# Moving the zero write, the spread of output tiles, the row writes and the split of the last sums in an eight-core attention and expert kernel

**Profile.** One profiled execution on the slowest core, in us unless ns is written; L12 is line 12 of the kernel. 1 busy time (PEld: TensorE's weight loads), 2 busy tenths in 40 slices (PEclk: granted clock), 3 DMA queues, 4 the chain that ended last, 5 costly groups with the idle time before them and its releaser, 6 DMA issues.

```text
span 558.8 us, 8024 instructions; the slowest of 8 cores (538.8 to 558.8 us)
## 1 busy us (share of the span) xinstructions
PE 419.1 (75%) x2186; PEld 200.4 (36%) x2186; DVE 251.0 (45%) x472; ACT 206.9 (37%) x351; POOL 123.7 (22%) x184
## 2 busy tenths in 40 slices
PE   1799999999000499999695479969799999960184
PEld 0245555555000155555352244423233444420010
DVE  1266766774000367667764342501132105377742
ACT  1244554454100155674243253202222323634444
POOL 9950000006000001101158500160000004233340
PEclk9999999999655599999797887997899999995575
DMA  7999999908999217256357986793665569987675
GB/s 101 158 171 166 160 157 186 148 2 168 234 216 276 75 67 168 79 131 114 57 147 163 203 265 122 167 275 94 133 130 135 115 152 244 182 239 256 191 218 232
DMA packets 77112, 90.75 MB, mean 162 GB/s; under 512 B 45704, under 2 KB 47752, under 8 KB 77072
## 3 DMA queue, kind: packets, MB, share of 16 engines
q0 software_dynamic: 21888, 46.18, 44.9%
q1 hardware_dynamic: 49536, 28.86, 22.0%
q10 hardware_dynamic: 5648, 15.21, 7.4%
HBM read 75.58 MB, written 33.82 MB: 196 GB/s over the span
## 4 chain that ended last, share of the span: by engine, by line
PE 54%; DMA 12%; DVE 11%; another core or an unknown queue 9%; issue 6%; POOL 5%; ACT 2%; DVEq 0%; ACTq 0%; SPq 0%; POOLq 0%
PE psP L314 23%; PE pr L391 21%; PE psY L335 5%; DMA W<-xh 4%; DMA xs_d<-X,slot 3%; POOL xs_d L227 3%; DMA out<-z 2%; DMA xsT<-xs_d 2%; DVE z L725 2%; DVE z L720 2%; DVE bns L561 1%; DVE bns L562 1%; POOL W L216 1%; POOL W L207 1%
## 5 line engine op out<-in xcount | busy, mean ns | idle before, releaser
L314 PE MATMUL psP<-W 128*128 128x384 bf16 (+1 forms) x960 | 176.7, 345 | 22.0 <-DMA W<-wp 11.6
L391 PE MATMUL pr<-W,xsT 128*128 x624 | 145.9, 392 | 12.5 <-DMA xsT<-xs_d 6.6
L314 PEld LDWEIGHTS psP<-W 128*128 128x128 bf16 x960 | 93.7, 99 | 99.8 <-issue 32.9
L391 PEld LDWEIGHTS pr<-W,xsT 128*128 128x128 bf16 x624 | 61.6, 100 | 93.9 <-issue 29.9
L216 POOL DMA_DIRECT2D W<-we x64 | 34.4, 682 | 229.8 <-PE psP L314 229.8
L848 ACT CAST yb<-pr 128x1024 bf16<-128x1024 f32 x39 | 39.3, 1011 | 104.2 <-PE pr L391 84.2
L335 PE MATMUL psY<-wob,X 128*128 128x512 bf16 x160 | 38.8, 398 | 48.9 <-DVE xr L529 48.9
L529 DVE TENSOR_TENSOR kv<-psP,vb 128x384 f32<-128x384 f32 (+1 forms) x40 | 23.4, 584 | 73.5 <-DMA xs_d<-X 48.6
L820 ACT ACTIVATE th<-psP 128x384 f32<-128x384 f32 (+1 forms) x40 | 20.5, 512 | 95.7 <-PE psP L314 93.9
L290 POOL DMA_INDIRECT g1b<-ys_d,slot x16 | 15.3, 955 | 134.9 <-DMA ys_d<-yb 84.5
L827 ACT ACTIVATE lnv<-mv,eps 128x1 f32<-128x1 f32 x32 | 9.4, 295 | 95.0 <-DVE neg L525 91.4
(11 more groups left out here) (138 smaller groups left out, 370.7 us busy)
## 6 DMA issues: line engine op xcount, KB each, us to landing
W<-we POOLq DMA_DIRECT2D x64, 256.0 KB, 31.9
ys_d<-yb SPq DMA_DIRECT2D x39, 256.0 KB
xr<-xt SPq DMA_DIRECT2D x16, 512.0 KB, 6.0
out<-z ACTq DMA_DIRECT2D x16, 512.0 KB
xs_d<-X ACTq DMA_DIRECT2D x1, 6656.0 KB, 55.0
W<-wp POOLq DMA_DIRECT2D x24, 256.0 KB, 29.8
W<-xh POOLq DMA_DIRECT2D x16, 192.0 KB, 36.4
wob<-wo POOLq DMA_DIRECT2D x1, 2048.0 KB, 55.0
```

The lines of the kernel that those rows point to most:

```text
L314: ins = t.matmul(psP[n % 4][:, 0:CHUNKS[c][1] * 128], wcol(ec, kind, dc), xcol(c, dc), start=(dc == 0), stop=(dc == DC - 1))
L391: ins = t.matmul(ps[:, h * 512:(h + 1) * 512], xsT[j % NX][:, dc * 128:(dc + 1) * 128], W[dc][:, bass.ds(col + 512 if h else col, 512)], s ...
```

**Starting point.**

| what | before |
|---|---|
| time, median of 3 runs | 562.2 us (558.24 to 565.66) |
| time of the profiled execution | 560.52 us |
| its span on the slowest core, and of all cores | 558.8 us; 538.8 to 558.8 us |
| TensorE busy | 419.1 us (75%) |
| VectorE busy | 251.0 us (45%) |
| ScalarE busy | 206.9 us (37%) |
| GpSimd busy | 123.7 us (22%) |
| the chain that ended last, by engine | PE 54%, DMA 12%, DVE 11%, another core or an unknown queue 9%, issue 6%, POOL 5% |
| DMA busy share in tenths, slices of 14 us from 0 to 182 us | 7 9 9 9 9 9 9 9 0 8 9 9 9 |
| busy from 185 to 233 us (48 us) | TensorE 43.06 us, VectorE 31.26 us |
| last sums on TensorE | 3.9 us a tile; the chain waits 4.11 and 5.50 us for two gathers |

**Reference program.**

```python
# attention part, per sequence; then x = layernorm(x + attention)
k = x @ Wk.T;  v = x @ Wv.T;  r = sigmoid(x @ Wr.T)
decay = exp(-exp(time_decay));  eu = exp(time_first);  kv = k * v
def step(state, kv_t):
    return (decay * state + kv_t, state + eu * kv_t)   # carries state, emits wkv_t
x = layernorm(x + (r * wkv) @ Wo.T)

# expert part; then x = layernorm(x + experts)
router_weights = softmax(x @ W_router.T + b_router)     # 8 experts
topk_w, topk_idx = top_k(router_weights, 2)             # all other weights are 0
expert_out[e] = x @ W_experts[e].T + b_experts[e]
x = layernorm(x + sum over e of expert_out[e] * weight[e])
```

**Modification.** The zero write is issued by ScalarE after unit 8 of the first pass and no longer after the 25th unit. The first ten output tiles go into seven units of the second pass by the list MIX, one or two in each, and the router's steps follow two units later; ranking comes within unit 12 of the second pass. GpSimd writes the rows of tiles 0 to 7 between the loads of expert blocks, starting before the last units, and those of tiles 8 and 9 behind the last unit, with the second half of expert 7 after them. Eight tiles are combined on VectorE, five of whose buffers are no longer shared, and eight are summed on TensorE; the gathers of tiles 10 to 15 go into the places of expert weights and wait for no earlier sum. SyncE and no longer ScalarE issues the output stores, and the stores of tiles 8 to 15 count on one semaphore.

```diff
...
 NE = 8
 TT = 16
 TA = 10
+ND = 8
 CHUNKS = ((0, 4), (4, 3), (7, 3), (10, 3), (13, 3))
 FIRST = [(c, ec) for ec in range(DC) for c in range(3)]
 SECOND = [(c, ec) for ec in range(DC) for c in (3, 4)]
...
 NF = len(FIRST)
 NU = len(UNITS)
 NX = 5
+MIX = ((0,), (1, 2), (3,), (4, 5), (6,), (7, 8), (9,))
 TB = TT - TA
 EARLY = 13
 NT = 39
...
 
-            o = (i - TA) * 1024 + k * 128
+            o = (i - ND) * 256 + k * 128
             return X1[:, o:o + 128]
+
+        def gplace(i, k):
+
+            if i < TA:
+                return (g1b, g2b)[k][i % 2][:, :]
+            return W[i - TA][:, k * 1024:(k + 1) * 1024]
+
+        def zplace(i):
+
+            if i >= ND:
+                return W[i - ND][:, 4096:6144].bitcast(F32)
+            if i in (4, 6):
+                return X1[:, (i - 2) * 1024:i * 1024].bitcast(F32)
+            return z[(0, 1, 2, 0, None, 1, None, 2)[i]][:, :]
 
         block = outer.enter_context(nc.Block())
 
...
             g.wait_ge(pe_r, NF)
             expert(2)
             expert(3)
-            for ec in range(7):
+            for ec in range(5):
                 g.wait_ge(pe_r, NF + 2 * ec + 2)
                 behind(ec)
             g.wait_ge(d_zero, 16)
             g.wait_ge(slot_done, 1)
             g.wait_ge(x1_done, TA)
-            scatter(range(0, 5), d_scA)
+            for ec in (5, 6):
+                scatter(range(3 * ec - 15, 3 * ec - 12), d_scA)
+                g.wait_ge(pe_r, NF + 2 * ec + 2)
+                behind(ec)
+            scatter((6, 7), d_scA)
+            g.wait_ge(pe_r, NU - 1)
+            expert(7, range(4))
             g.wait_ge(pe_r, NU)
             behind(7)
-            expert(7)
-            scatter(range(5, TA), d_scA)
+            scatter((8, 9), d_scA)
+            expert(7, range(4, 8))
             g.wait_ge(slot_done, 2)
             g.wait_ge(x1_done, TT)
             scatter(range(TA, TT), d_scB)
...
                         g.wait_ge(d_ys[i], 16 * len(range(i, NT, 3)))
-                if t - 2 >= TA:
-                    g.wait_ge(pe_sum, t - 1 - TA)
-                elif t >= 2:
+                if 2 <= t < TA:
                     g.wait_ge(z_done, t - 1)
-                for k, (dst, s) in enumerate(((g1b, d_g1), (g2b, d_g2))):
+                for k in range(2):
                     g.indirect_dma_start(
-                        out=dst[t % 2][:], out_offset=None, in_=ys_d[0:(ATILES if t < TA else NT) * 128, :],
+                        out=gplace(t, k), out_offset=None, in_=ys_d[0:(ATILES if t < TA else NT) * 128, :],
                         in_offset=bass.IndirectOffsetOnAxis(ap=slot[:, k * TT + t:k * TT + t + 1], axis=0)
-                    ).then_inc(s[t % 2], 16)
+                    ).then_inc((d_g1, d_g2)[k][t % 2] if t < TA else d_gt[t - TA], 16)
 
...
             def total(i):
 
-                t.wait_ge(dg_done, i - TA + 1)
+                t.wait_ge(dg_done, i - ND + 1)
                 t.wait_ge(gT_ev, 2)
-                if i < TA + 3:
-                    t.wait_ge(yb_ev, NT - 2 + i - TA)
+                if i < ND + 3:
+                    t.wait_ge(yb_ev, NT - 2 + i - ND)
                 else:
                     t.wait_ge(o_done, i - 2)
-                ps = pr[(i - TA) % 3]
+                ps = pr[(i - ND) % 3]
                 for h in range(2):
                     hs = slice(h * 512, (h + 1) * 512)
                     t.matmul(ps[:, hs], ident[:], X1[:, i * 1024 + h * 512:i * 1024 + (h + 1) * 512],
                              start=True, stop=False)
                     t.matmul(ps[:, hs], gT[:, i % 8 * 128:(i % 8 + 1) * 128], bexb[:, hs], start=False, stop=False)
-                t.wait_ge(d_g1[i % 2], 16 * (i // 2 + 1))
-                for h in range(2):
-                    hs = slice(h * 512, (h + 1) * 512)
-                    t.matmul(ps[:, hs], dcol_of(i, 0), g1b[i % 2][:, hs], start=False, stop=False)
-                t.wait_ge(d_g2[i % 2], 16 * (i // 2 + 1))
-                for h in range(2):
-                    hs = slice(h * 512, (h + 1) * 512)
-                    ins = t.matmul(ps[:, hs], dcol_of(i, 1), g2b[i % 2][:, hs], start=False, stop=True)
+                for k in range(2):
+                    if i < TA:
+                        t.wait_ge((d_g1, d_g2)[k][i % 2], 16 * (i // 2 + 1))
+                    elif k == 0:
+                        t.wait_ge(d_gt[i - TA], 32)
+                    for h in range(2):
+                        hs = slice(h * 512, (h + 1) * 512)
+                        ins = t.matmul(ps[:, hs], dcol_of(i, k), gplace(i, k)[:, hs], start=False, stop=(k == 1))
                 ins.then_inc(pe_sum, 1)
...
-            for k in range(TA // 2):
+            for k, tiles in enumerate(MIX):
                 u = NF + 1 + k
                 unit(u, (0,))
-                if k:
-                    otr(2 * k - 2)
-                omm(2 * k)
-                if k:
-                    ort(2 * k - 2)
-                unit(u, (1, 2))
-                if k:
-                    otr(2 * k - 1)
-                omm(2 * k + 1)
-                if k:
-                    ort(2 * k - 1)
-            unit(NF + 6, (0,))
+                for m, i in enumerate(tiles):
+                    if m:
+                        unit(u, (1, 2))
+                    if i > 1:
+                        otr(i - 2)
+                    omm(i)
+                    if i > 1:
+                        ort(i - 2)
+                if len(tiles) == 1:
+                    unit(u, (1, 2))
+            unit(NF + 8, (0,))
             otr(8)
-            unit(NF + 6, (1, 2))
...
-            unit(NF + 9)
+            unit(NF + 9, (2,))
             unit(NF + 10)
+            unit(NF + 11)
+            unit(NF + 12, (0,))
             rank(0)
-            for u in range(NF + 11, NU):
+            unit(NF + 12, (1, 2))
...
-            for i in range(TA, TT):
+            for i in range(ND, TT):
                 total(i)
...
+            def offsets(grp):
+                nt, et, te_, per_tile, per_exp = views(grp)
+                tt(et(rca), et(lg), per_tile(mx1), ALU.subtract).then_inc(dl_done, 1)
...
             def combine(i):
-                zt = z[i % 3]
-                if i >= 3:
-                    v.wait_ge(d_out[i % 3], 16 * (i // 3))
+                zt = zplace(i)
+                if i in (3, 5, 7):
+                    v.wait_ge(d_out[{3: 0, 5: 1, 7: 2}[i]], 16)
                 if i == 0:
-                    v.wait_ge(bia_done, TA)
+                    v.wait_ge(bia_done, ND)
...
-            for k in range(TA // 2):
-                norm(2 * k)
+            for k, tiles in enumerate(MIX):
+                norm(tiles[0])
                 if UNITS[NF + 1 + k] == (4, 0):
                     v.wait_ge(d_zero, 16)
                 unit(NF + 1 + k)
-                norm(2 * k + 1)
-            unit(NF + 6)
-            unit(NF + 7)
+                for i in tiles[1:]:
+                    norm(i)
+            unit(NF + 8)
+            unit(NF + 9)
             v.wait_ge(pe_rt, TA)
             top2(0, (0,))
-            unit(NF + 8)
+            unit(NF + 10)
...
-            unit(NF + 10)
+            unit(NF + 11)
             slots(0)
-            for u in range(NF + 11, NU):
+            unit(NF + 12)
+            offsets(0)
+            unit(NF + 13)
+            gates(0)
+            for u in range(NF + 14, NU):
                 unit(u)
             for i in range(TA, TT):
                 norm(i)
-            gates(0)
             v.wait_ge(pe_rt, TT)
             top2(1)
             slots(1)
+            offsets(1)
             gates(1)
-            for i in range(TA):
+            for i in range(ND):
                 bias(i)
-            for i in range(TA):
+            for i in range(ND):
                 combine(i)
-            for i in range(TA, TT):
-                diagonals(i)
-            for i in range(TA, TT):
-                v.wait_ge(pe_sum, i - TA + 1)
-                moments(pr[(i - TA) % 3], i, mv2, neg2, ln2_done)
+                if 2 <= i < 6:
+                    diagonals(ND + 2 * i - 4)
+                    diagonals(ND + 2 * i - 3)
+            for i in range(ND, TT):
+                v.wait_ge(pe_sum, i - ND + 1)
+                moments(pr[(i - ND) % 3], i, mv2, neg2, ln2_done)
 
...
-            def store(i):
-                s.wait_ge(o_done, i + 1)
-                s.dma_start(out=out[i * 128:(i + 1) * 128, :], in_=z[i % 3][:]).then_inc(d_out[i % 3], 16)
-
             def final(i):
                 s.wait_ge(ln2_done, i + 1)
                 scale_shift(i, mv2, neg2, rs2, nm2)
-                if i >= TA:
-                    s.wait_ge(d_out[i % 3], 16 * (i // 3))
-                s.activation(out=z[i % 3][:], in_=z[i % 3][:] if i < TA else pr[(i - TA) % 3][:, :], func=AF.Identity,
+                s.activation(out=zplace(i), in_=zplace(i) if i < ND else pr[(i - ND) % 3][:, :], func=AF.Identity,
```

(134 more changed lines are left out.)

**After the run.** The kernel now needs 10.6% less time.

The changed kernel takes 506.09 us (median of 4 runs) against 563.65 us for the kernel before: 57.6 us less by the medians, and a ratio of 0.894, 95% interval 0.885 to 0.904. Some executions of any kernel here are a few per cent slower than its others; the ratios compare the fast executions alone, while the medians take in all, so that a ratio need not be the quotient of the medians. The forecast was 492 us with a range of 478 to 512.

The account below looks back on a forecast made before the run. Three idle stretches were taken to bound the kernel where the change acts: the wait for the zeros, the row writes before the experts, and the tail. 562 - 44 - 15 - 11 = 492 us, range 478 to 512.

Parts of the forecast that it names:

- The zeros: Between first and second pass: the 48.26 us wait goes, the early zero write landing at 120 to 135 us; 44 us saved.
- The rival: First pass: zeros and weights share full queues and starve it by the wait removed; about 560 us, within 2% 0.03.
- The rows: Last unit to experts, 45 us: eight of ten tiles written earlier, last six output tiles then limit; 15 us saved.
- The tail: After the store VectorE waits for: fewer combines and early gathers, less the cost of two more sums; 11 us saved.
- The combines: VectorE in the tail, about 5 us per tile: combining two fewer saves 10 us.
- The sums: TensorE in the tail: two more sums at 3.9 us return 8 us of the saving.
- The early gathers: Tail, where TensorE's sums wait for gathers: issuing them early saves 9.6 us (4.11 and 5.50).

**Why the total fell in the range although one term failed and another was met by luck.**

The main cause of the gain is the zero write. Issued early it lands before anybody waits for it, and TensorE goes straight from the first pass into the second. With this edit alone the kernel before took 0.913 of its time on one chip, about 48 us less than its 554.08; with all the other edits and the zero write late again it took 0.984, about 9 us less. The two multiply to 0.899, and the whole change measured 0.894.

The zeros. The prediction held that a wait of 48 us would go, that the write would land between 120 and 135 us and that the weights of the first pass would not be held up: 44 us. The write was issued at 62.6 and landed at 127.5 us. The stretch from the first output product to the end of the units fell from 160.9 to 109.3 us on the slowest cores, 51.7 us, of which spreading the output tiles gave about 1. The first pass took as long as before: TensorE's first output product came at 128.6 us and not 128.2 (median of the cores).

The rival, a first pass starved by two full streams, did not come because there was nothing left to starve: the last of the first pass's weights had landed at 63.7 us, 1.1 us after the zero write was issued. What shared the engines with the zeros were loads for later, and these were slowed. From 66 to 112 us GpSimd's queue moved 4.24 MB and not 6.90; on the slowest cores the output matrix landed at 84.4 us and not 76.2, and the weights of the first two experts at 123.0 and 140.8 us and not 100.8 and 112.5. The matrix is first read at 131 us and the experts at 289.8, so nobody waited. The Trainium skill, DMA: Bandwidth & Descriptors, section Queues, rings and completion order, says that each DMA engine serves the queues that have work for it in turn, a packet at a time. The trace agrees as far as it shows this: both streams went on together, the zeros to their landing in 64.9 us, the loads at a lower rate.

The rows. The step that failed is that, with eight of ten tiles' rows issued before or around the last units, the last six output tiles would be the limit, and that 15 us would be saved between the last unit and the experts. That stretch grew, from 45.7 to 49.5 us on the slowest cores (median of the cores 46.0 and 50.5), and TensorE waited 17.4 us for the first rows after it had done its last output tile. The rows begin 13 us before the end of the units (227.4 against 240.3 us), but the last rows are issued behind seven weight blocks and land 21.06 us after the last of them is issued, and the DMA engines are full from 240 us until the experts begin. With the old order of rows put back in the changed kernel, the stretch was 45.7 us (median of the cores), so by one profile of each the new order costs 3 to 5 us there and gains none. With the 2 MB of expert 7's weights left out, and TensorE's wait for them, it was 37.9 us, and then on two of the eight cores the last output tile did end last. So what is in the queue after the last unit sets the start of the experts on most cores, and neither GpSimd's place in its program nor TensorE does. Issuing six weight blocks ahead of the rows as soon as their places were free did not shorten it: the kernel took 503.71 us, against 502.15 us for the changed kernel on the same chip, with intervals that overlap. The old order, which has no block behind the last rows, did by those 3 to 5 us.

The tail. From the first expert product to the end of the span the slowest cores took 222.6 us before and 212.8 after, 9.8 us less where 11 was forecast (its parts, 10 and 9.6 less 8, add up to 11.6), but not from the parts named, so the size was met by luck. The combines do as forecast: from the end of the wait for the store to the last tile VectorE needs 491.66 to 527.4 us for seven tiles before, 439.70 to 465.0 us for five after, 10.4 us less. The sums give most of it back: 22.9 us for six before (528.2 to 551.2), 31.5 us for eight after (463.7 to 495.3). The early gathers, put down at 9.6 us, bring little, since GpSimd issues them in order behind the gather of tile 9, which waits for a combine; the chain still has gathers of 7.22 and 6.73 us. Together the three gave 3.0 us, from the last expert product to the last sum. The other 6.5 us come before that: the last expert product ends 156.1 us after the first and not 162.6 us. But this compares core 3 before with core 7 after, and before the change the cores themselves ranged from 149 to 163 us. By the median of the cores the whole stretch fell from 213.9 to 208.2 us; with the early zeros alone it was 212.9, so some 5 us belong to the other edits. Which of them was not taken apart.

The sum of the forecast was 70 us and the measured gain is 57.6. By the stretches of the slowest cores the zeros' stretch gave about 8 us more than written down and the tail 1 us less, while the rows cost 4 us where 15 were to come. The rows' 19 us, less the 8 of the zeros' stretch, are most of the 14 us between 492 and 506. That the total stayed in the range owes something to luck, since one miss partly made up for the other.

**What to carry to other kernels.**

A bulk fill that nobody needs early should be issued where it has its whole duration before its first reader; look for a stretch in which an engine does nothing and the DMA engines are full, and ask which transfer the wait is for. Where the engines are full already, the fill takes from the other queue what it moves itself: look up when the loads in that queue land and when each is first read, and start the fill where those still to come have time. Moving a transfer earlier in the issuing engine's program gains nothing when the same bytes still have to leave the queue before the reader; count the bytes that stand in the queue at the last moment, and take some out to test it.

**What the runs showed of the hardware beyond that.**

From 66 to 112 us the DMA share was 1.03 at 163 GB/s without the zero write and 1.06 at 220 GB/s with it. This is no spare room: the loads convert float32 to bf16 and are counted as stored, and by what they read both kernels moved 14.3 MB in these 46 us. The loads' own rate fell from 150 to 92 GB/s as stored (6.90 and 4.24 MB). So GB/s of streams with and without conversion are not to be compared as they stand.

The first transposed load of the rows took 7.55 and 7.11 us on core 7 in the two kernels that issued four weight blocks behind the last rows, and 4.00 and 3.69 us in the two that did not. The Trainium skill, DMA: Bandwidth & Descriptors, section Issuing engines are not separate DMA queues, says that transfers of different issuing engines run on the same DMA engines and interleave; the four numbers agree with that, but no run moved these blocks alone.
